# First attention, last batch: the softmax sums accumulated by ACT in place of a DVE reduction

**Profiler page.** The page is one execution under the profiler, slowest core; times in us unless marked ns, Lnnn a source line. Parts: engine busy times, 40 slices in busy tenths (PEclk is TensorE's granted clock), DMA queues, the critical chain, the costliest instruction groups (busy, mean ns, idle before and its releaser), DMA issues. The chain is left out here.

```text
span 860.7 us, 18210 instructions
## 1 busy us (share of the span) xinstructions
PE 792.9 (92%) x6116; PEld 692.5 (80%) x6116; DVE 605.0 (70%) x1469; ACT 462.4 (54%) x1003; POOL 465.6 (54%) x501
## 2 busy tenths in 40 slices
PE   6789999999999999999999887998999999829997
PEld 5677988888888888888888666788788889728996
DVE  4676767677776676776776764884878889507996
ACT  4565565575565656556555542562355555305763
POOL 0366564556556656555655662442227776524665
PEclk9999999999999999999999988797899999967999
DMA  6402012012102102101100102611325555435653
GB/s 224 135 2 61 14 62 74 24 40 74 49 12 72 49 12 72 59 26 48 61 24 14 38 13 85 232 33 47 137 99 129 140 153 112 54 51 181 200 177 97
DMA packets 51932, 68.57 MB, mean 80 GB/s; under 512 B 8751, under 2 KB 46119, under 8 KB 50727
## 3 DMA queue, kind: packets, MB, share of 16 engines
q1 hardware_dynamic: 45735, 59.51, 21.6%
q0 software_dynamic: 6144, 8.39, 5.5%
HBM read 51.11 MB, written 16.78 MB: 79 GB/s over the span
## 5 line engine op out<-in xcount | busy, mean ns | idle before, releaser
L640 POOL TENSOR_TENSOR a_prob<-a_prob,a_negmax 128x480 f32<-128x480 f32 x128 | 123.7, 988 | 203.0 <-DVE a_negmax L811 203.0
L583 ACT ACTIVATE a_prob<-a_prob,a_rstd_b 128x240 f32<-128x240 f32 x256 | 112.9, 490 | 81.9 <-POOL a_prob L640 80.2
L648 POOL TENSOR_TENSOR a_prob<-a_prob,a_rden 128x480 f32<-128x480 f32 x128 | 123.8, 989 | 1.6 <-DVE a_rden L821 1.6
L682 DVE TENSOR_TENSOR a_otl<-ap_pv,a_oth 128x512 fp32r<-128x512 f32 x64 | 44.2, 691 | 111.5 <-ACT a_oth L574 111.5
L802 DVE TENSOR_TENSOR a_prob<-ap_sim,a_bias 128x480 f32<-128x480 f32 x128 | 77.6, 647 | 6.2 <-PE ap_sim L437 6.2
L437 PEld LDWEIGHTS ap_sim<-a_kt,a_qt 64*128 64x128 f32 x1024 | 62.1, 187 | 23.8 <-issue 22.7
L343 PE MATMUL ap_job<-a_xth,a_wqhi 128*128 128x256 f32 x256 | 77.3, 302 | 2.8 <-ACT a_v L544 1.7
L450 PE MATMUL ap_t<-ident,a_prob 128*120 128x128 f32 x512 | 69.6, 278 | 9.4 <-POOL a_prob L648 9.4
L811 DVE TENSOR_REDUCE a_negmax<-a_prob 128x4 f32<-128x480 f32 x128 | 76.8, 641 | 0.0
L819 DVE TENSOR_REDUCE a_den<-a_prob 128x8 f32<-128x960 f32 x64 | 73.0, 1141 | 1.9 <-POOL a_prob L648 1.9
L437 PE MATMUL ap_sim<-a_kt,a_qt 64*128 64x120 f32 x1024 | 73.9, 284 | 0.0
(11 more groups left out here) (317 smaller groups left out, 2265.7 us busy)
## 6 DMA issues: line engine op xcount, KB each, us to landing
expert_raw<-in_we SPq DMA_DIRECT2D x8, 1536.0 KB, 7.8
a_xt<-in_xt SPq DMA_DIRECT2D x16, 256.0 KB, 3.4
a_xin<-in_x SPq DMA_DIRECT2D x16, 256.0 KB, 4.1
a_xres<-in_x SPq DMA_DIRECT2D x16, 256.0 KB, 2.8
x<-a_x SPq DMA_DIRECT2D x16, 256.0 KB, 4.2
xn<-a_xn SPq DMA_DIRECT2D x16, 256.0 KB, 2.2
l_x<-x SPq DMA_DIRECT2D x16, 256.0 KB, 3.4
l_xr<-x SPq DMA_DIRECT2D x16, 256.0 KB, 2.7
```

Of the source, the lines that this page charges most:

```text
L583: last = nc.scalar.activation(ap, ap, ACT.Exp, scale=rstd_x[b.par][:, t:t + 1])
L640: nc.gpsimd.tensor_tensor(ap, ap, negmax[g % 2][:, odd, :].unsqueeze(2).to_broadcast([P, TT * 2, J]), ALU.add).then_inc(shifted, 1)
L648: nc.gpsimd.tensor_tensor(ap, ap, rden[g % 2][:, odd, :].unsqueeze(2).to_broadcast([P, TT * 2, J]), ALU.mult).then_inc(normed, 1)
```

**Timings so far.**

| what | before |
|---|---|
| time, median of 3 runs | 861.26 us (859.87 to 862.56) |
| the profiled execution: time | 862.67 us |
| its span | 860.7 us |
| mean granted TensorE clock | 0.958 of full speed |
| busy: PE / DVE / ACT / POOL | 92% / 70% / 54% / 54% |
| L819 DVE, the sums: 64 operations | 73.0 us, mean 1141 ns |
| L583 ACT, the exponentials: 256 operations | 112.9 us, mean 490 ns |
| L640, L648 POOL, shift and normalise: 128 operations each | mean 988 and 989 ns |

**Computes.**

```python
def _L0_xattn_ref(x, context, mask, Wq, Wkv, Wout, b_out):   # 16 heads of 64, 120 context rows
    q = x @ Wq.T
    k, v = jnp.split(context @ Wkv.T, 2, axis=-1)
    ...
    sim = jnp.einsum('bhid,bhjd->bhij', q, k) * SCALE
    sim = jnp.where(mask[:, None, None, :], sim, max_neg)
    attn = jax.nn.softmax(sim, axis=-1)
    out = jnp.einsum('bhij,bhjd->bhid', attn, v)
    out = out.transpose(0, 2, 1, 3).reshape(B, Nq, HEADS * DIM_HEAD)
    return out @ Wout.T + b_out
...
x = x + _L0_xattn_ref(_layernorm(x, axis=-1), ctx_1024, mask, Wq, Wkv, Wout, b_out)
x = x + _L0_ffn_ref(_layernorm(x, axis=-1), Wg, W1, W2, W3)      # top-512 tokens for each of 8 experts
x = x + _L1_xattn_ref(...)
x = x + _L1_ffn_ref(...)
```

**Change tried.** In the last batch alone (`final(b)`), ACT's exponentials are eight operations of 120 columns per group in place of four of 240, each with `accum_out`, which writes the sum of its section to `den`. Ahead of them ACT waits until `den`'s buffer has been read by the reciprocal of two groups before. DVE leaves out its reduction there and keeps the reciprocal. The other 15 batches are as before.

```diff
                 act.wait_ge(shifted, 2 * n + odd + 1)
+                if final(b):
+                    if odd == 0:
+                        act.wait_ge(inverted, n - 1)
+                    for n_of in range(2 * TT):
+                        ap = prob[g % 4][:, odd, n_of, :]
+                        last = nc.scalar.activation(ap, ap, ACT.Exp, scale=rstd_x[b.par][:, n_of // 2:n_of // 2 + 1],
+                                                    accum_out=den[g % 2][:, odd, n_of:n_of + 1])
+                    last.then_inc(exped, 1)
+                    return
                 for t in range(TT):
                     ap = prob[g % 4][:, odd, 2 * t:2 * t + 2, :]
                     last = nc.scalar.activation(ap, ap, ACT.Exp, scale=rstd_x[b.par][:, t:t + 1])
@@
                 dve.wait_ge(exped, 2 * n + 2)
                 if b.at_least(1) or g >= 1:
                     dve.wait_ge(normed, 2 * n)
-                nc.vector.tensor_reduce(den[g % 2][:, :, :], prob[g % 4][:, :, :, :], AX.X, ALU.add).then_inc(summed, 1)
-                dve.wait_ge(summed, n + 1)
+                if not final(b):
+                    nc.vector.tensor_reduce(den[g % 2][:, :, :], prob[g % 4][:, :, :, :], AX.X, ALU.add).then_inc(summed, 1)
+                    dve.wait_ge(summed, n + 1)
                 nc.vector.reciprocal(rden[g % 2][:, :, :], den[g % 2][:, :, :]).then_inc(inverted, 1)
```

**Forecast.** In the last batch no engine was taken as full; a loop through DVE, POOL and ACT sets the pace. Two delays of 1.6 us, 3.2 us in all, reach the end, giving 864.5 us, range 862.9 to 868.0.

**Outcome.** The edit cost 0.65% of the run time.

| | before | after |
|---|---|---|
| time, median | 860.62 us (6 runs, 858.94 to 862.56) | 865.97 us (6 runs, 865.06 to 869.28) |
| ratio after/before, 95% interval | | 1.0065, 1.0043 to 1.0088 |
| profiled execution: time, span | 862.67 us, 860.7 us | 867.03 us, 865.0 us |
| mean granted TensorE clock | 0.958 | 0.955 |

The change made the kernel slower by 5.4 us between the medians, 0.65% by the ratio. In the kernel after, the exponentials are at L586 in the last batch and at L592 (L583 before) elsewhere. The other lines shown have moved by 9 or 10: the mask bias from L802 to L811, the maxima from L811 to L820, `a_otl` from L682 to L691, the shift and the normalisation from L640 and L648 to L649 and L657, the reciprocal from L821 to L831.

A forecast was written before the change was run, and what follows sets the result against it.

The forecast's parts named there:

- The longer exponentials: Last batch, ACT: eight operations take 3.4 us, 1.6 more per group; groups 0 and 1 delay batch 14's projection 3.2 us.
- the clock: Output projection of batch 14: a longer gap before it may cost PE clock, adding up to 3 us.
- the likeliest case: Whole kernel: 0.43 us per accumulating operation, 3.2 us reaching the end, 864.5 us.
- DVE's sums were off the path: Last batch, DVE: removing 1.14 us per group releases nothing in groups 0 to 2; in group 3 PE has output matmuls meanwhile.
- The price of an accumulating operation: ACT, 120 columns: between half and all of 0.455 us, plus 0.10; 0.33 to 0.55 us, likeliest 0.43.
- groups 2 and 3 would hide ACT's growth: Last batch: PE's projection covers ACT's growth in group 2, the output of the last batch covers it in group 3.

**Why the prediction was right, and what it left out.**

The kernel was forecast slower, at 864.5 us in a range of 862.9 to 868.0; it took 865.97 us against 860.62 us before (ratio 1.0065, 1.0043 to 1.0088). The direction and the mechanism held; two terms of the sum were off. From the 861.26 us then on record the forecast was a rise of 3.2 us; the medians rose by 5.4. The longer exponentials were forecast 0.55 us too dear (3.2 us against 2.65), the clock 1.34 us too cheap (nothing in the likeliest case), and these partly cancel, so that 864.5 came within 1.5 us is in part luck.

**The main cause.** In the last batch's groups 0 and 1, ACT's exponentials stand ahead of its copy to `a_oth`, DVE waits for that copy before it can go on to the next group's mask bias, and the output projection of batch 14 waits for the second `a_otl`. The eight accumulating operations of a group take 3.04 us where four plain ones took 1.67 and 1.73. This moved the projection 2.65 us later against the scores of the batch's group 0 (17.07 us behind them, 14.42 before). With accumulation in groups 2 and 3 alone the projection started at 14.41 us and the kernel took 861.99 us, no different from before (ratio 1.0003, 0.9976 to 1.0030). With the accumulation in all four groups and the copy to `a_oth` put ahead of the exponentials in groups 0 and 1, the projection started at 13.05 us and the kernel took 859.59 us.

**That DVE's sums were off the path** held. With the four reductions kept beside the accumulation, and every tile in its place, the projection started at 17.08 us and the kernel took 865.99 us, as without them: the sums taken off DVE (four of 1.14 us) had stood in time in which DVE waits for ACT or PE (with them back, 3.35 us of such a wait was still left ahead of the second `a_otl`).

**The price of an accumulating operation** was taken as likeliest 0.43 us, from half and all of a 240-column exponential plus the read. It measured 0.38: about 0.29 from the activation's start to the read's, and 0.09 more to the next. So the two groups grew by 1.37 and 1.31 us, not by 1.6 each, and the projection started 2.65 us later, not 3.2.

**The failed step: the clock was left out of the likeliest case.** The prediction named a possible loss of clock ahead of the projection and put it into the range's upper end alone, as up to 3 us without a working. It came: between the scores of group 2 and the projection PE did nothing but eight transposes (two bursts of 0.65 us, behind gaps of 2.23 and 0.29 us), then stood for another 1.45 us, and the projection's first twelve matmuls ran at a pitch of 0.21 us with a granted clock of 0.50, the rest at 0.11 with 1.00: the levels of 1.2 and 2.4 GHz. Its length grew from 5.43 to 6.77 us, by 1.34. With 27 matmuls put into these gaps the projection started just as late (17.08 us), ran in 5.42 us at a granted clock of 1.00, and the kernel took 863.68 us (ratio to before 1.0025, 1.0004 to 1.0046), though 1.1 us of what was gained in the last batch lay behind the projection. The Trainium skill, in "TensorE: Matmul & The Clock Gate", section "What's actually happening", says of this clock that the throttled state is the default and activity releases it; the run with the filled gaps agrees.

**That groups 2 and 3 would hide ACT's growth** held: in group 2 the copy waited 2.38 us for PE after the exponentials were done, and behind the projection the way to the last scores took 24.98 us where it took 25.08 before. In group 3 the reciprocal did come earlier, by 0.9 us against the projection's end (519.10 - 510.27 = 8.83 us behind it, 514.82 - 505.06 = 9.76 before), and so did POOL's normalisation, but PE reached its transposes only later, at 523.90 without a wait:

```profile
519.38 1.93 POOL L657 TENSOR_TENSOR a_prob<-a_prob,a_rden 128x480 f32<-128x480 f32 x2 [0.65 <-DVE a_rden L831]
```

This row is from POOL's timeline in the kernel after; the normalisation ends about 521.3, 2.6 us before PE takes it up.

**What stays open.** From the scores of the last batch's group 0 on PE to the batch's last scores on DVE the kernel after took 48.82 us, before 44.93: this explains 3.89 of the 5.4 us between the medians. In the profiled executions the scores of that group 0 came 1.22 us later than before (486.43 against 485.21), in code that the change doesn't touch. 0.45 of it was there at the first group's maxima (31.69 against 31.23 us); the rest is four output projections of middle batches that took 5.61 us in place of 5.42. One of the fourteen took 5.61 us in the kernel before too, five did in the kernel after, and none with the four reductions kept, though all three kernels have the same instructions there. Some 0.8 us was given back behind the last scores (the spans differ by 4.3 us). So the 1.22 us need not belong to the change; with one trace of each kernel this stays open.

**What to carry to other kernels.**

Moving work from a busier engine to a less busy one pays only if it shortens the wait that ends last; ask which instruction stands next in the receiving engine's program, and who waits for it. Here the copy behind the exponentials set three engines' pace, and with that copy moved ahead the kernel lost nothing that could be measured (859.59 us beside 861.18 before, ratio 0.9981, 0.9953 to 1.0010). When a delay lengthens PE's gaps ahead of a burst of matmuls, price a part of the burst (here twelve of 48) at the lower clock in the likeliest case, not only in the range.

**What the runs showed of the hardware beyond that.**

- An exponential of 120 columns with an accumulator costs almost what one of 240 columns without costs: one every 0.38 us against one every 0.42 (1.67 us for four in group 0), read included.
- A tile of 64 bytes per partition more in front of others, read by nobody, went with 3.66 us lost before the last batch: there all fourteen output projections of 48 matmuls took 5.65 to 5.72 us. Without it each took about 5.42 or 5.61 us; of the fourteen, between none and five took 5.61 in the traces of kernels with the same instructions and tiles there. So a projection has more than one length at full clock; what sets it, and whether it is the new addresses with the tile, was not tried.
- The length of a half-clock spell differs between nearly the same instructions: with the projection starting equally late (17.07 to 17.08 us), it took 6.77 us in the kernel after, 7.17 with the four reductions kept, and 8.12 with the extra tile as well, where it is some 0.3 us longer at full clock too. An estimate of such a loss from these three needs a range of about 1 us.
